# Scores of the first pair in two runs: tiles 0 to 7 as soon as they are turned, then tiles 8 to 12

## The chip, the cores and the metric

The kernel runs on one core of a Trainium2 chip. The metric is device time in microseconds (us). Three runs of the kernel before took 1295.37, 1295.41 and 1298.61 us, with a median of 1295.41 us. The profile is of one execution on that core, whose span from the first to the last instruction is 1291.8 us.

## The reference

The input x has 32 sequences of 64 tokens with 512 features, and each sequence has a context of 1601 rows of 512 features. Three layers follow one another, each added to x after a layer norm:

```
x = x + xattn(layernorm(x), ctx)     # attention over the context
x = x + attn(layernorm(x))           # gated recurrence over the 64 tokens
x = x + ffn(layernorm(x))            # 8 experts, two for each token
```

The change lies in the first layer:

```
Sim  = hc @ w1 + ctx @ w2 + (hc * w3) @ ctx.T + b   # scores, 64 x 1601 for a sequence
A    = softmax(Sim, axis=2)
hq   = A @ ctx                                      # values
Batt = softmax(max(Sim, axis=2), axis=1)
bar  = Batt @ hc
out  = concat(hc, hq, hc*hq, hc*bar) @ W_qv + b_qv
```

## The kernel before, in words

The attention layer works on 16 pairs of sequences. A pair fills the 128 partitions: 64 tokens of one sequence and 64 of the other. Its context is cut into 13 tiles of 128 rows, the last of 65. Tiles 0 to 5 (TWO = 6 of them, the buffers `ctx_two`, which for the even pairs lie in the buffer `x2`) are loaded together. Tiles 6 to 12 (`ctx_one`) are loaded in four parts: 6 and 7, 8 and 9, 10, and 11 with the tail 12 (`PARTS_ONE`).

Every engine has its own instruction stream, written out by hand, and takes it in order; semaphores join them. For each pair the work goes in these stages:

- VectorE (DVE) turns the context tiles in blocks of 32 by 32 into `ctxT` (line 648, and line 666 for the tail). `turn_part` does one of the four parts and counts up the semaphore `turned`; `turn_ahead` does pieces of the six tiles that are loaded together.
- ScalarE (ACT) makes the 16 blocks of the queries, `qr` (line 540; `qr` also lies in `x2`, so the profile and the listings of instructions below call it `x`), and counts them in `q_ready`.
- TensorE (PE) makes the scores (line 410). `scores` goes over 16 blocks of 32 features, four groups of 32 rows (`a`) and two sequences (`b`), which is 128 matmuls into the four banks of `S`. Each matmul has a row of 13 tiles of 32 columns (416), or 12 tiles (384) where the short tail ends. They appear in the trace as 256 matmuls and 256 weight loads, two of each for one matmul of the program.
- DVE takes the row maxima of `S` (lines 673 to 679) and the column `tcol` (line 747). ACT takes the exponentials (line 592). PE turns the probabilities in four groups (line 385), through two banks `T`; ACT and DVE copy them out to `probsT` (line 507). The first group is copied by DVE, groups 1 to 3 by ACT. Group 2 of the turning uses the bank that group 0 had, and waits for DVE's copy.
- PE multiplies the probabilities with the context (line 445, `values`), then come the products with `W_qv`.

From the second pair on the stages overlap: PE has the values and the products of one pair ahead of the scores of the next. The first pair has nothing ahead of it. There PE has the queries, then waits for `turned` to reach 4 (all four parts) and for `q_ready` (lines 477 and 478), and then computes all scores. Ahead of that, DVE turns tiles 6 and 7, then tiles 0 to 5 of the one sequence and of the other, does the small step of line 690, and then turns the parts 8 and 9, 10, and 11 with 12.

After the first pair's maxima and `tcol`, DVE's stream has a turn of the second pair's tiles 0 and 1 (`turn_ahead(f + 1, ..., loads, (0,))`, line 749), which waits for the load `ctx_two` of the second pair. The copy of the first group of probabilities (line 750) stands behind it in that stream. SyncE (SP) issues that load at the end of its opening list (line 266), behind the whole context of the first pair, a piece of x and 4 MB of weights.

Of the kernel before, what the change touches and what calls it, by code (L numbers as in the profile page):

```python
# [44 lines left out]
TWO = 6  # L45
TAIL_POS = 12
AV_ORDER = [*range(TWO, 13), *range(TWO)]
PARTS_ONE = [(6, 2, False), (8, 2, False), (10, 1, False), (11, 1, True)]
PART_ENDS = [1, 3, 4, 6]
AT_TILES = [(0, 4), (4, 3), (7, 3), (10, 3)]  # L50
AT_AFTER = [1, 3, 4, 4]
EXPS = 4
Q = 32
# [3 lines left out]
def turn_order(front, back):  # L57

    bank = ([], [])
    if back:  # L60
        bank[1].append("trow")
        bank[0].append("hqh")
    for q in range(len(AT_TILES) if front else 0):
        bank[(q + 1) % 2].append(f"probs{q}")
# [8 lines left out]
def turn(bank, name, p, step):  # L73


    if step == "first":
        return FIRST_TURNS[bank].index(name)
    order = LAST_TURNS if step == "last" else FULL_TURNS
    return len(FIRST_TURNS[bank]) + p * len(FULL_TURNS[bank]) + order[bank].index(name)


def before(p):

    return p - 1, "first" if isinstance(p, int) and p == 0 else "full"


def later(p, n):

    return not isinstance(p, int) or p >= n


def cross_attention(nc, sh, ident, x, ctx, w_sim, b_sim, W_qv, b_qv, x1, x1_last, x2, ahead, rows):
    D, C, JT, JMAIN, JTAIL, PAIRS = sh.D, sh.C, sh.JT, sh.JMAIN, sh.JTAIL, sh.PAIRS
    ONE = JT - TWO
    DB = D // Q
    sems = []

    with ExitStack() as stack:
        def sb(name, shape, dt=F32):
            return stack.enter_context(nc.sbuf_tensor(name, shape, dt))  # L100

        def sem(name):
            sems.append(nc.alloc_semaphore(name=name))
            return sems[-1]


        ctx_two = [[x2[:, b * TWO:(b + 1) * TWO, :] for b in range(2)], [sb(f"ctx_two{b}", [P, TWO, D]) for b in range(2)]]
        ctx_one = [sb(f"ctx_one{b}", [P, ONE, D]) for b in range(2)]
        qr = x2[:, 2 * TWO:2 * TWO + C, :].rearrange("p c (e i) -> p (c e) i", e=QUADS)
        w0, w3 = sb("w0", [P, C, D]), sb("w3", [P, C, D])  # L110

        ctxT = sb("ctxT", [P, JT, 2, DB, Q])
# [41 lines left out]
        S = stack.enter_context(nc.psum_tensor("S", [P, 4, 512], F32))  # L154
# [12 lines left out]
        ctx_one_in = [sem(f"ctx_one_in{i}") for i in range(len(PARTS_ONE))]  # L167
        tail_zero = sem("tail_zero")
        zero_set, zero_out = sem("zero_set"), sem("zero_out")
        turned = sem("turned")  # L170
        av_one = sem("av_one")
        x1_out = sem("x1_out")
        consts = sem("consts")
# [5 lines left out]
        q_full, q_ready = sem("q_full"), sem("q_ready")  # L179
# [4 lines left out]
        qk_done = sem("qk_done")  # L184
# [18 lines left out]
        def first(p):  # L203
            return isinstance(p, int) and p == 0
# [160 lines left out]
        def _(pe):  # L365
# [11 lines left out]
            def turn_probs(q, p, step):  # L377
                n0, n = AT_TILES[q]
                bank = (q + 1) % 2
                pe.wait_ge(exp_done, EXPS * (p + 1) + AT_AFTER[q])  # L380
                fill(bank, f"probs{q}", p, step)
                for i in range(n):
                    pos = AV_ORDER[n0 + i]
                    rows = tile_rows(pos)
                    last = pe.transpose(T[bank][0:rows, i * P:(i + 1) * P], probs[:, pos * P:pos * P + rows], ident[:])
                last.then_inc(t_full[bank], 1)
# [14 lines left out]
                    pe.matmul(S[:, e, :], spread[rows, :], hcT[fs][rows].rearrange("p c i -> p (c i)"),  # L401
                              start=True, stop=True).then_inc(q_full, 1)

            def scores():

                for k in range(DB):
                    for a in range(QUADS):
                        tiles = JT if a * Q < JTAIL else JT - 1
                        for b in range(2):
                            last = pe.matmul(S[64 * b:64 * b + 64, a, 0:tiles * Q], qr[a * Q:(a + 1) * Q, k, 64 * b:64 * b + 64],  # L410
                                             ctxT[a * Q:(a + 1) * Q, 0:tiles, b, k, :], start=(k == 0), stop=(k == DB - 1))
                return last

            def product(lhsT, w, chunks):
# [5 lines left out]
            def own_product(p, s, chunks):  # L420

                for c in chunks:
                    pe.wait_ge(wb_ready, 2 * (C * p + c + 1))
                    for b in range(2):
                        last = pe.matmul(Y[64 * b:64 * b + 64, :], hcT[s][:, c, 64 * b:64 * b + 64], wb[:, c % 2, b, :],  # L425
                                         start=c == 0, stop=False)
                    last.then_inc(wb_used, 1)

            def values(p, s, step):

                pe.wait_ge(hqh_ready, p)
                for n, pos in enumerate(AV_ORDER):
                    for q in range(len(AT_TILES)):
                        if AT_TILES[q][0] == n:
                            pe.wait_ge(t_free[(q + 1) % 2], turn((q + 1) % 2, f"probs{q}", *before(p)) + 1)
                    if n == 2 and step != "last":
                        spread_queries(p + 1, 1 - s)
                    if n == 1:
                        pe.wait_ge(tcol_ready, p + 1)
                        fill(1, "trow", p, step)  # L440
                        pe.transpose(T[1][0:1, 0:P], tcol[:], ident[:]).then_inc(t_full[1], 1)
                    for b in range(2):
                        rows = tile_rows(pos)
                        src, i = context(s, b, pos)
                        last = pe.matmul(O[64 * b:64 * b + 64, :], probsT[0:rows, n, 64 * b:64 * b + 64],  # L445
                                         src[0:rows, i, :], start=(n == 0), stop=(n == JT - 1))
                    if n in PART_ENDS:
                        last.then_inc(av_one, 1)
                    if n == 3:

                        pe.wait_ge(x1_ready, p)
                        pe.wait_ge(brow_ready, p + 1)
                        pe.matmul(Y[:, 0:P], ones1[:], brow[:], start=True, stop=True).then_inc(brow_full, 1)
                last.then_inc(av_done, 1)

            def body(p, s, step, loads):

                front, back = step != "last", step != "first"
                f, fs = p + 1, (1 - s) if back else 0
                half = C // 2  # L460
                if back:
                    values(p, s, step)
                    pe.wait_ge(hcb_step, p + 1)
                    own_product(p, s, (0,))
                    pe.wait_ge(hqh_ready, p + 1)
                    turn_tile(0, "hqh", tok_rows, p, step)
                    own_product(p, s, (1,))
                    if first(p):
                        pe.wait_ge(w12_in, 16)
                    pe.wait_ge(hqT_ready, p + 1)  # L470
                    product(hqT, 0, range(C))
                else:
                    pe.wait_ge(spread_ready, QUADS)
                    turn_tokens(f)
                    spread_queries(f, fs)
                if front:
                    pe.wait_ge(turned, len(PARTS_ONE) * (f + 1))
                    pe.wait_ge(q_ready, DB * (f + 1))
                    scores().then_inc(qk_done, 1)
                if back:  # L480
                    pe.wait_ge(t_free[0], turn(0, "hqh", p, step) + 1)
                    product(f3, C, range(half))
                    own_product(p, s, range(half, C))
                if front:
                    turn_probs(0, p, step)
                    turn_probs(1, p, step)
                if back:
                    product(f3, C, range(half, C)).then_inc(y_done, 1)
                if front:
                    turn_probs(2, p, step)  # L490
                    turn_probs(3, p, step)
                if loads is not None:
                    turn_tokens(f + 1)
# [6 lines left out]
        def drain_probs(eng, copy, q, p, step):  # L500

            bank = (q + 1) % 2
            n0, n = AT_TILES[q]
            eng.wait_ge(av_done, p + 1)
# [122 lines left out]
        def _(dve):  # L627
# [18 lines left out]
            def turn_tiles(pos, n, src, i, b):  # L646

                return dve.transpose(ctxT[:, pos:pos + n, b], src[:, i:i + n, :].rearrange("p t (k r) -> p t k r", r=Q))  # L648

            def turn_ahead(f, fs, loads, turns):  # L650

                if loads is not None:
                    dve.wait_ge(ctx_two_in[fs], 32 * (loads - 1 if fs == 0 else loads))
                    if later(f, 1):
                        dve.wait_ge(qk_done, f)
                for u in turns:
                    turn_tiles(u // 2 * 2, 2, ctx_two[fs][u % 2], u // 2 * 2, u % 2)

            def turn_part(f, i):

# [20 lines left out]
            def body(p, s, step, loads):  # L681
# [19 lines left out]
                if back and front:  # L701
                    turn_ahead(f, fs, None, (3,))
# [66 lines left out]
            turn_part(0, 0)  # L769
            for b in range(2):  # L770
                dve.wait_ge(first_two[b], 16)
                turn_ahead(0, 0, None, range(b, TWO, 2))
            bodies(dve, body)

    nc.clear_and_free_semaphores(sems)
# [1641 lines left out]
```

## Time and profile before

| | |
|---|---|
| median of three runs | 1295.41 us |
| span of the profiled execution | 1291.8 us |
| what lies around the span (1295.4 less 1291.8) | 3.6 us |
| PE busy | 1199.7 us, 93% of the span |
| DVE busy | 724.5 us, 56% |
| ACT busy | 451.4 us, 35% |
| first pair's scores on PE | 27.54 to 41.67 us |
| second pair's scores on PE | 69.29 to 80.71 us |

The profiled execution's own time is known as its span; the time beyond it is taken from the median. PE is the engine that is busy nearly always. At the start it is not: in the first fortieth of the span (32 us) it is busy for two tenths. Times in the rows below count from the first instruction. A matmul's end is modelled, so its start is the better mark.

### The profile page before, as it was taken

The page shows a single profiled execution, that of the slowest core. Times are in us where ns is not written, and L with a number is a line of the kernel's source. Part 1 is how long each engine was busy: PE and PEld are TensorE (multiplying, and loading weights), DVE is VectorE, ACT ScalarE, POOL GpSimd, SP SyncE. Part 2 cuts the span into 40 slices and gives each one's busy share as a digit, 9 for nine tenths or more (in the row PEclk, how much of TensorE's full clock was granted, in tenths as well). Part 3 has the DMA queues.
Part 4 walks back from the last instruction along what each step waited for, and adds up shares of the span by engine and source line. Part 5 has one row for each costly group of instructions (what it writes and reads, how often), then busy time and mean ns, then how long its engine had stood idle before and what let it go on. Part 6 is the DMA issues. An engine that isn't in the chain of part 4 may idle for free. (4 is left out here: it accounts for less than half of the span.)

```text
span 1291.8 us, 29814 instructions
## 1 busy us (share of the span) xinstructions
PE 1199.7 (93%) x10484; PEld 737.6 (57%) x10485; DVE 724.5 (56%) x1508; ACT 451.4 (35%) x1006; POOL 592.5 (46%) x641
## 2 busy tenths in 40 slices
PE   2899999999999999999989699996799999999993
PEld 1344444444444444444457477774688888888882
DVE  5555567655557755556379768887532232323235
ACT  3443445443445543445146234443112121111110
POOL 1113333223333222333059578886396665521972
PEclk9999999999999999999999799997899999999997
DMA  9645665455676555667365567642124344412556
GB/s 332 242 165 185 229 236 204 159 186 169 224 236 218 165 181 168 210 221 225 118 222 147 172 168 242 203 136 107 50 81 166 118 154 155 153 58 75 156 159 187
DMA packets 110308, 225.50 MB, mean 175 GB/s; under 512 B 10104, under 2 KB 46584, under 8 KB 106144
## 3 DMA queue, kind: packets, MB, share of 16 engines
q1 hardware_dynamic: 94032, 181.32, 42.2%
q0 software_dynamic: 10288, 33.57, 7.7%
q10 hardware_dynamic: 5920, 9.72, 2.4%
q8 instruction: 42, 0.69, 0.2%
q14 instruction: 26, 0.21, 0.1%
HBM read 178.95 MB, written 45.61 MB: 174 GB/s over the span
## 5 line engine op out<-in xcount | busy, mean ns | idle before, releaser
L340 POOL TENSOR_TENSOR wb<-wb,w 128x512 f32<-128x512 f32 x120 | 149.4, 1278 | 328.5 <-ACT wb L526 328.5
L410 PE MATMUL S<-ctxT,x 32*64 32x416 f32 (+1 forms) x4096 | 185.4, 511 | 13.3 <-DVE ctxT L666 13.3
L410 PEld LDWEIGHTS S<-ctxT,x 32*64 32x64 f32 x4096 | 108.9, 133 | 91.1 <-issue 44.0
L648 DVE STREAM_TRANSPOSE ctxT<-ctx_one 128x1024 f32<-128x1024 f32 (+1 forms) x128 | 115.0, 947 | 23.4 <-DMA ctx_one<-in_ctx_dram 23.3
L445 PE MATMUL O<-ctx_one,probsT 128*64 128x512 f32 (+1 forms) x448 | 110.4, 608 | 0.0
L540 ACT ACTIVATE x<-S,w2R,w3R 128x128 f32<-128x128 f32 x256 | 93.6, 492 | 19.2 <-PE S L401 19.2
L2059 POOL TENSOR_TENSOR w_low<-w_low,w_high 128x2048 fp32r<-128x2048 f32 x21 | 96.8, 4611 | 1.7
L2237 DVE TENSOR_TENSOR f_hL<-f_TH,f_hH 128x512 fp32r<-128x512 f32 x39 | 27.0, 692 | 116.8 <-ACT f_hH L2197 116.8
L2202 ACT ACTIVATE sg<-f_G 128x512 f32<-128x512 f32 x39 | 23.3, 598 | 194.3 <-PE f_G L2144 194.3
L526 ACT ACTIVATE wb<-w,hcb 128x512 f32<-128x512 f32 x120 | 77.6, 746 | 0.0
L1522 PE MATMUL Pb<-w_high 128*32 128x128 f32 x2016 | 69.8, 280 | 6.4 <-DVE w_high L1813 6.3
L592 ACT ACTIVATE ctxT<-S,nmx 128x768 f32<-128x768 f32 (+1 forms) x64 | 37.2, 593 | 104.8 <-DVE nmx L679 104.8
L673 DVE TENSOR_REDUCE mx<-S 128x1 f32<-128x832 f32 x16 | 16.4, 1025 | 91.9 <-PE S L410 91.9
L2142 PE MATMUL f_Dn<-w_high,f_hH 128*128 x156 | 64.8, 415 | 1.9 <-DVE f_hL L2237 1.6
L634 DVE BATCH_NORM_STATS2 stats<-x_sb 128x6 f32<-128x512 f32 x16 | 11.1, 692 | 96.3 <-DMA x_sb<-in_x_dram 96.3
L425 PE MATMUL Y<-wb,hcT 128*64 128x512 f32 x256 | 64.7, 605 | 0.0
L2142 PE MATMUL f_U<-w_high,f_xH 128*128 x156 | 64.3, 412 | 0.0
L1522 PEld LDWEIGHTS Pb<-w_high 128*32 128x32 f32 x2016 | 52.3, 111 | 20.7 <-DVE w_high L1813 17.3
L2142 PE MATMUL f_G<-w_high,f_xH 128*128 x156 | 61.6, 395 | 1.6 <-DVE f_xL L2231 1.6
L417 PE MATMUL Y<-w,f 128*128 128x512 f32 x128 | 61.8, 606 | 0.0
L519 ACT ACTIVATE tok_rows<-x_sb,nr,rstd 128x512 f32<-128x512 f32 x16 | 13.0, 813 | 139.0 <-POOL nr L333 139.0
L2144 PE MATMUL f_G<-w_high,f_xL 128*128 x156 | 61.5, 394 | 0.0
(294 smaller groups left out, 2582.5 us busy)
## 6 DMA issues: line engine op xcount, KB each, us to landing
ctx_one<-in_ctx_dram SPq DMA_DIRECT2D x64, 512.0 KB, 4.6
x<-in_ctx_dram SPq DMA_DIRECT2D x16, 1536.0 KB, 9.5
ctx_two<-in_ctx_dram SPq DMA_DIRECT2D x16, 1536.0 KB
ctx_one<-in_ctx_dram SPq DMA_DIRECT2D x64, 256.0 KB, 5.3
w_low<-_L_ffn_gate_up_proj_dram POOLq DMA_DIRECT2D x10, 1024.0 KB, 7.8
f_xt<-routed_x SPq DMA_DIRECT2D x39, 256.0 KB, 2.7
routed_y<-f_yt SPq DMA_DIRECT2D x39, 256.0 KB, 2.0
routed_y<-zero SPq DMA_DIRECT2D x24, 256.0 KB, 10.4
```

The source lines that it names most:

```text
L340: pool.tensor_tensor(wb[:, slot, b], wb[:, slot, b], w0[:, c], ALU.add).then_inc(wb_ready, 1)
L410: last = pe.matmul(S[64 * b:64 * b + 64, a, 0:tiles * Q], qr[a * Q:(a + 1) * Q, k, 64 * b:64 * b + 64], ctxT[a * Q:(a + 1) * Q, 0:tiles, b ...
L417: last = pe.matmul(Y[:], lhsT[:, c, :], w12[:, w + c, :], start=False, stop=(w > 0 and c == C - 1))
L425: last = pe.matmul(Y[64 * b:64 * b + 64, :], hcT[s][:, c, 64 * b:64 * b + 64], wb[:, c % 2, b, :], start=c == 0, stop=False)
L445: last = pe.matmul(O[64 * b:64 * b + 64, :], probsT[0:rows, n, 64 * b:64 * b + 64], src[0:rows, i, :], start=(n == 0), stop=(n == JT - 1))
L526: act.activation(wb[:, c % 2, b], w3[:, c], ACT.Copy, scale=hcb[:, c, b:b + 1]).then_inc(wb_step, 1)
L540: act.activation(qr[:, k, :], S[:, e, c * P:(c + 1) * P], ACT.Identity, scale=w3R[:, k:k + 1], bias=w2R[:, k:k + 1]).then_inc(q_ready, 1)
L648: return dve.transpose(ctxT[:, pos:pos + n, b], src[:, i:i + n, :].rearrange("p t (k r) -> p t k r", r=Q))
L1522: last = pe.matmul(Pb[o * B:(o + 1) * B, 0:P], src[:, c, prev, :], WrT[:, c, o * P:(o + 1) * P], start=(c == 0), stop=(c == C - 1))
L2059: pool.tensor_tensor(low, low.bitcast(F32), high[:, e % SLOTS, part].bitcast(F32), ALU.subtract).then_inc(w_parts, 1)
L2142: pe.matmul(bank[:], aH[:, c, :], high[:, slot, part, c, :], start=(c == 0), stop=False)
L2144: last = pe.matmul(bank[:], aL[:, c, :], high[:, slot, part, c, :], start=False, stop=(c == C - 1))
```

## The change

`scores` takes two new arguments, the first tile and the end, and computes those tiles only. In the first step PE waits for the queries, for the first part (tiles 6 and 7) and for a new semaphore `two_turned`, which the last turn of tiles 0 to 5 counts up. Then it computes tiles 0 to 7 (`EARLY` = 8) for all 16 blocks of features. Then it waits for all four parts, and computes tiles 8 to 12 for all 16 blocks. `qk_done` follows the second run. The other 15 pairs are computed as before.

```
+EARLY = TWO + PARTS_ONE[0][1]
...
+            def scores(t0=0, t1=JT):
 
                 for k in range(DB):
                     for a in range(QUADS):
-                        tiles = JT if a * Q < JTAIL else JT - 1
+                        end = t1 if a * Q < JTAIL else min(t1, JT - 1)
                         for b in range(2):
-                            last = pe.matmul(S[64 * b:64 * b + 64, a, 0:tiles * Q], qr[a * Q:(a + 1) * Q, k, 64 * b:64 * b + 64],
-                                             ctxT[a * Q:(a + 1) * Q, 0:tiles, b, k, :], start=(k == 0), stop=(k == DB - 1))
+                            last = pe.matmul(S[64 * b:64 * b + 64, a, t0 * Q:end * Q], qr[a * Q:(a + 1) * Q, k, 64 * b:64 * b + 64],
+                                             ctxT[a * Q:(a + 1) * Q, t0:end, b, k, :], start=(k == 0), stop=(k == DB - 1))
...
-                if front:
+                if step == "first":
+                    pe.wait_ge(q_ready, DB)
+                    pe.wait_ge(turned, 1)
+                    pe.wait_ge(two_turned, 1)
+                    scores(0, EARLY)
+                    pe.wait_ge(turned, len(PARTS_ONE))
+                    scores(EARLY, JT).then_inc(qk_done, 1)
+                elif front:
...
                 dve.wait_ge(first_two[b], 16)
-                turn_ahead(0, 0, None, range(b, TWO, 2))
+                last = turn_ahead(0, 0, None, range(b, TWO, 2))
+            last.then_inc(two_turned, 1)
```

PE's stream before, from the spread of the queries over the first pair's scores to the first turn of the probabilities (`x` is `qr`, and the names in brackets are the semaphores waited for):

```order
L401 MATMUL S<-hcT,spread 128x512 x3
L410 MATMUL S<-ctxT,x 64x416 [waits q_ready,turned]
L410 MATMUL S<-ctxT,x 64x416 x5
L410 MATMUL S<-ctxT,x 64x384 x2
...
L385 MATMUL T<-ident,ctxT 128x128 [waits t_free1,exp_done]
```

PE's stream at the same place now (the lines of this file are one further on):

```order
L402 MATMUL S<-hcT,spread 128x512 x3
L411 MATMUL S<-ctxT,x 64x256 [waits two_turned,turned,q_ready]
L411 MATMUL S<-ctxT,x 64x256 x127
L411 MATMUL S<-ctxT,x 64x160 [waits turned]
L411 MATMUL S<-ctxT,x 64x160 x5
L411 MATMUL S<-ctxT,x 64x128 x2
...
L386 MATMUL T<-ident,ctxT 128x128 [waits t_free1,exp_done]
```

The 128 matmuls of 416 or 384 columns have become 128 of 256 columns and 128 of 160 or 128, with a wait between them.

DVE's stream before, from the last small steps on the first pair's maxima to the sum of the exponentials (`ctx_two` is the second pair's context):

```order
L679 TENSOR_SCALAR nmx<-mx 128x1 [waits mx_done]
L747 TENSOR_SCALAR tcol<-mx,s,bsim_b 128x1 [waits s1_ready]
L648 STREAM_TRANSPOSE ctxT<-ctx_two 128x2x512 [waits qk_done,ctx_two_in1]
L507 COPY probsT<-T 128x512 [waits t_full1,av_done]
L752 TENSOR_REDUCE zsum<-z 128x1 [waits exp_done]
```

DVE's stream at the same place now:

```order
L688 TENSOR_SCALAR nmx<-mx 128x1 [waits mx_done]
L756 TENSOR_SCALAR tcol<-mx,s,bsim_b 128x1 [waits s1_ready]
L656 STREAM_TRANSPOSE ctxT<-ctx_two 128x2x512 [waits qk_done,ctx_two_in1]
L515 COPY probsT<-T 128x512 [waits t_full1,av_done]
L761 TENSOR_REDUCE zsum<-z 128x1 [waits exp_done]
```

Nothing moved on DVE here; only the line numbers differ.

## Rows read from the trace of the kernel before

**Rows 1.** Busy time of each engine in one stretch, 50 to 500 us.

```profile
core 0: us, PE busy (x) PEld busy (x) DVE busy (x) ACT busy (x) POOL busy (x), PEclk, DMA share, GB/s
50.00:500.00 450.00, 449.94 (x4361) 196.47 (x4363) 278.56 (x467) 201.53 (x480) 143.18 (x132) 1.00 0.59 202
```

**Rows 2.** Timeline to the first scores: start, us, instruction, [idle before <- releaser].

```profile
14.29 5.70 ACT L540 ACTIVATE x<-S,w2R,w3R 128x128 f32<-128x128 f32 x16 [2.16 <-PE S L401]
17.12 3.50 DVE L648 STREAM_TRANSPOSE ctxT<-x 128x1024 f32<-128x1024 f32 x3 [1.52 <-DMA x<-in_ctx_dram]
24.42 3.42 SPq L241 DMA_DIRECT2D ctx_two<-in_ctx_dram  x2
26.23 1.26 DVE L666 STREAM_TRANSPOSE ctxT<-ctx_one 96x512 f32<-96x512 f32 x2
27.54 14.13 PE L410 MATMUL S<-ctxT,x 32*64 32x416 f32 x256 [13.27 <-DVE ctxT L666]
```

**Rows 3.** Timeline from the end of the first scores to the probabilities.

```profile
41.80 1.02 DVE L673 TENSOR_REDUCE mx<-S 128x1 f32<-128x832 f32 x1 [13.24 <-PE S L410]
44.05 0.27 DVE L747 TENSOR_SCALAR tcol<-mx,s,bsim_b 128x1 f32<-128x1 f32 x1
44.17 0.90 ACT L592 ACTIVATE ctxT<-S,nmx 128x768 f32<-128x768 f32 x1 [13.79 <-DVE nmx L679]
45.16 1.25 DVE L648 STREAM_TRANSPOSE ctxT<-ctx_two 128x1024 f32<-128x1024 f32 x1 [0.84 <-DMA ctx_two<-in_ctx_dram]
45.22 1.09 PE L385 MATMUL T<-ident,ctxT 128*128 128x128 f32 x7 [3.55 <-ACT ctxT L592]
46.33 0.65 DVE L507 COPY probsT<-T 128x512 f32<-128x512 f32 x1
46.72 0.28 ACT L509 COPY probsT<-T 65x128 f32<-65x128 f32 x1
47.13 1.51 PE L385 MATMUL T<-ident,ctxT 128*128 128x128 f32 x6 [0.82 <-DVE probsT L507]
49.42 1.41 PE L445 MATMUL O<-ctx_one,probsT 128*64 128x512 f32 x4
```

**Rows 4.** Busy time, clock and DMA in stretches of one us around the landing.

```profile
41.00:42.00 1.00, 0.67 (x14) 0.00 (x0) 0.20 (x1) 0.00 (x0) 0.00 (x0) 1.00 0.99 418
42.00:43.00 1.00, 0.00 (x0) 0.00 (x0) 1.00 (x2) 0.00 (x0) 0.00 (x0) 1.00 0.39 152
43.00:44.00 1.00, 0.00 (x0) 0.00 (x0) 0.93 (x4) 0.00 (x0) 0.00 (x0) 1.00 0.12 37
44.00:45.00 1.00, 0.00 (x0) 0.00 (x0) 0.32 (x2) 0.83 (x2) 0.00 (x0) 1.00 0.06 25
45.00:46.00 1.00, 0.79 (x6) 0.67 (x7) 0.84 (x1) 1.00 (x7) 0.00 (x0) 1.00 0.00 0
```

**Rows 5.** Timeline of PE's weight loads in the first scores.

```profile
28.92 0.33 PEld L410 LDWEIGHTS S<-ctxT,x 32*64 32x64 f32 x8 [0.37 <-issue]
29.56 0.38 PEld L410 LDWEIGHTS S<-ctxT,x 32*64 32x64 f32 x8 [0.32 <-issue]
34.51 0.50 PEld L410 LDWEIGHTS S<-ctxT,x 32*64 32x64 f32 x16 [0.17 <-issue]
35.21 0.50 PEld L410 LDWEIGHTS S<-ctxT,x 32*64 32x64 f32 x16 [0.20 <-issue]
```

**Rows 6.** Busy time and clock in longer stretches (columns as in rows 1).

```profile
27.54:33.20 5.66, 5.66 (x72) 3.53 (x80) 0.92 (x4) 0.81 (x1) 0.74 (x2) 1.00 1.03 384
69.29:80.71 11.42, 11.42 (x258) 6.80 (x257) 1.09 (x4) 0.81 (x1) 2.46 (x4) 1.00 0.34 140
46.87:50.07 3.20, 2.94 (x12) 2.29 (x14) 3.17 (x7) 1.62 (x4) 0.00 (x0) 0.50 0.00 0
```

**Rows 7.** DMA queues from 26 to 46 us: packets, MB, share of 16 engines.

```profile
q8 instruction: 2, 0.03, 0.7%
```

More of the change, by code:

```diff
@@ L169, in cross_attention @@
         zero_set, zero_out = sem("zero_set"), sem("zero_out")
-        turned = sem("turned")
+        turned, two_turned = sem("turned"), sem("two_turned")
         av_one = sem("av_one")
@@ L402, in spread_queries @@
                               start=True, stop=True).then_inc(q_full, 1)
-            def scores():
+            def scores(t0=0, t1=JT):
                 for k in range(DB):
                     for a in range(QUADS):
-                        tiles = JT if a * Q < JTAIL else JT - 1
+                        end = t1 if a * Q < JTAIL else min(t1, JT - 1)
                         for b in range(2):
-                            last = pe.matmul(S[64 * b:64 * b + 64, a, 0:tiles * Q], qr[a * Q:(a + 1) * Q, k, 64 * b:64 * b + 64],
-                                             ctxT[a * Q:(a + 1) * Q, 0:tiles, b, k, :], start=(k == 0), stop=(k == DB - 1))
+                            last = pe.matmul(S[64 * b:64 * b + 64, a, t0 * Q:end * Q], qr[a * Q:(a + 1) * Q, k, 64 * b:64 * b + 64],
+                                             ctxT[a * Q:(a + 1) * Q, t0:end, b, k, :], start=(k == 0), stop=(k == DB - 1))
                 return last
@@ L656, in turn_ahead @@
                 for u in turns:
-                    turn_tiles(u // 2 * 2, 2, ctx_two[fs][u % 2], u // 2 * 2, u % 2)
+                    last = turn_tiles(u // 2 * 2, 2, ctx_two[fs][u % 2], u // 2 * 2, u % 2)
+                return last
             def turn_part(f, i):
```

## The prediction

> **What bounds the kernel now.** I read busy time by stretch first. From 50 to 500 us PE is busy for 449.94 of 450 us [rows 1], so nothing inside the attention loop can hide behind another engine, and a microsecond won or lost before PE's values of the first pair is carried through to the end of that stage. I then read the timeline of the opening, the only place where PE waits long in this stage and the only place that the change touches.
>
> PE starts the first scores at 27.54, after 13.27 us idle, when DVE has turned the tail tile (26.23 + 1.26 = 27.49); they last 14.13 us, to 41.67 [rows 2]. Then DVE takes maxima and `tcol`, which ends at 44.05 + 0.27 = 44.32. And there stands the row on which everything hangs: DVE's next instruction, a turn of the second pair's tiles, starts only at 45.16, after 0.84 us idle that ended with the landing of `ctx_two` [rows 3]. Behind it in DVE's stream is the copy of the first group of probabilities (46.33 to 46.98), and at 47.13 PE turns the third group, released by that copy [rows 3]. So the chain into the values runs through a transfer, not through the scores.
>
> Last I looked at whether that transfer could be early. SP issues it from 24.42 to 27.84 [rows 2]. The DMA engines move 418 GB/s at a share of 0.99 at 41 to 42 us, then fall to 0.39, 0.12 and 0.06, and are empty from 45 [rows 4]. The queue drains at 44 to 45, and it is full until about 42.
>
> **The change part by part.** The sum is made against the profiled span of 1291.8 us; the median of the runs is 3.6 us longer, which I take as unchanged.
>
> *The early start.* Run 1 needs the queries (14.29 + 5.70 = 19.99) and the turned tiles 0 to 7 (17.12 + 3.50 = 20.62) [rows 2]. Before, PE followed DVE by 0.05 us, so run 1 starts at 20.67 instead of 27.54. The new semaphore rides on a turn that is there already: nothing. The new wait on PE holds only work that stood behind a later wait before: nothing.
>
> *Run 1, 128 matmuls of 256 columns.* The speed is not the same throughout. In the first stretch of the scores 8 loads come every 0.64 us (29.56 − 28.92), later 16 come every 0.70 us (35.21 − 34.51) [rows 5]; the slow stretch is 27.54 to 33.20, 72 matmuls in 5.66 us [rows 6]. The second pair's 256 take 11.42 us, all at the later speed [rows 6]. I call a group of 8 in the trace a step; the scores are 32 steps. A slow step is 0.64 us, a fast one 11.42 / 32 = 0.357. The mean width is 408 columns (three matmuls of 416 to one of 384), so by columns 256 make a slow step 0.64 × 256 / 408 = 0.40 and a fast one 0.224. All fast is 32 × 0.224 = 7.2 us, all slow 12.8. I take the same slow time as before, 5.66 us: 14 slow steps and 18 × 0.224 = 4.0, together 9.7, which ends at 30.3 (27.9 to 33.5). DVE has turned the rest at 27.49, so the second wait is free even at the early end.
>
> *Run 2, 128 matmuls of 160 or 128 columns.* Before shows no such narrow ones. By columns a fast step is 0.357 × 160 / 416 = 0.137, in all 4.4 us. But every matmul loads its weights again, and 16 loads keep the load path busy for 0.50 us [rows 5]: 16 × 0.50 = 8.0 us if that limits. The number of loads is what does not shrink, so I take 8.0. The scores then end at 38.3 (between 27.9 + 4.4 = 32.3 and 33.5 + 8.0 = 41.5), 3.4 us before 41.67.
>
> *What becomes of the 3.4 us.* From the end of the scores to the end of `tcol` DVE takes 44.32 − 41.67 = 2.65 us, so now it is through at 40.95. ACT's exponentials and its copy of group 1 (44.17 to 47.00 [rows 3]) move ahead by as much, and PE's first 7 turns as well. DVE then waits for `ctx_two`. SP's list and the gates of its waits are the same, so the landing stays, the turn starts at 45.16 and the copy ends at 46.98. The 0.84 us wait grows to 45.16 − 40.95 = 4.2 us. PE's turn of group 2 starts at 47.13 as before, and so does all that follows. The cover under which the whole gain vanishes is this transfer. Sum: 0 us at the span's end, **1291.8 + 3.6 = 1295.4 us**. For the lead to be lost whole, the scores need only end before 45.16 − 2.65 = 42.51; both ends of the estimate are.
>
> *PE's clock.* The granted clock is 0.50 from 46.87 to 50.07, the lower level of 1.2 GHz, after PE had been idle but for 7 turns since 41.67, and it is back at 2.4 GHz while PE works on [rows 3, 6]. With the change PE pauses longer before 47.13. But the stretch at the lower level is already there with the old pause, and PE resumes at the same moment, so I cost this at 0. The other end: a second such stretch of 3.20 us, of which half is lost, 1.6 us; or none, 1.6 us won.
>
> The Trainium skill, "TensorE: Matmul & The Clock Gate", section "HAM oscillation — how this bites in real kernels", says that a pause in the matmuls sends the clock to half and that the rise is paid again afterwards, which speaks against any change that lengthens a pause. By that rule the price is paid once in either kernel; the trace agrees with the fall after the pause (0.50 at 46.87).
>
> *Instructions.* PE gets 128 more matmuls, which the trace would show as 512 records. Two instruction packets came between 26 and 46 us, and took 0.7% of 16 engines over 20 us, 2.24 us together or 1.1 each [rows 7]. They pass through the engines that carry `ctx_two`. More of them can make a straggler of one engine and move the landing by nothing, or by 1.1 to 2.2 us. I take nothing, since 16 engines share them.
>
> The Trainium skill, "Runtime: NRT & Kernel Launch", section "Instruction fetch mechanics", says that engines refill their instruction memory by DMA in blocks of 256 instructions. By that, 512 more would be two more blocks, as an estimate; no row of before shows them.
>
> **The rivals.**
>
> *Faster, the transfer is no limit.* If `ctx_two` landed by 40.95, all 3.4 us would come through: 1292.0 (up to 1286.0 with the early end, 32.3). For it speaks that the wait was only 0.84 us in one execution, and that most of the traffic is over by 42.5. Against it speaks that the queue is full until 42 [rows 4]. A landing at 42.5 would give 44.32 − 42.5 = 1.8 us: 1293.6.
>
> *Slower by 10 us, issue is the limit.* If the slow step at the start is not set by columns but by how fast instructions come, it stays 0.64 us however narrow: run 1 takes 32 × 0.64 = 20.5 and ends at 41.1, and run 2 at the old fast step takes 11.4 and ends at 52.5. DVE would reach the turn at 55.2, 10.0 us after 45.16: 1305.4. It decides from a scores' end later than 42.51. For it: the gaps before those loads are put down to issue [rows 5]. Against it: the slow step takes close to twice the fast one, as the clock's two levels do.
>
> *Slower by 1 to 2 us, the landing is moved by instruction packets:* 1296.5 to 1297.6.
>
> *Slower by 1.6 us, the lower clock lasts longer:* 1297.0. For it the longer pause; against it that PE resumes at the same time.
>
> *The change does not do what it says,* PE finding another wait ahead of run 1: the scores end as before and the time is 1295.4 again, which time alone can't tell from the forecast.
>
> **How the numbers follow.** Forecast, the gain lost behind the transfer: 0.76 (with the last rival in it). Transfer no limit, in part or whole: 0.08, of which 0.03 gains more than 0.3%. Instruction packets: 0.07. Clock: 0.05. Issue: 0.04. What a measurement of this kernel tells from no change is about 0.3%, 3.9 us: under 1291.5 is faster, over 1299.3 slower. Faster 0.03, same 0.93, slower 0.04. The range reaches to the landing at 42.5 and a little beyond on the one side, and to two instruction packets on the other: 1293.0 to 1297.8.
>
> **What would show it.** In the profile after: line 411's matmuls start near 20.7 in two groups, and end between 32 and 42; the load path is near busy all through the second; DVE's turn of `ctx_two` starts at 45 or so with a wait of some 4 us on DMA in front (0.84 before); PE's turn of group 2 at 47.1, and the values at 49.4 (49.42 before [rows 3]). A turn of `ctx_two` before 44.3 would make the forecast wrong on the fast side; scores ending past 42.5, or a landing past 46, on the slow side.

## The result and the profile after

The change made the kernel slightly slower. The median is 1297.99 us over 20 runs, against 1296.32 us for the kernel before over 20 runs. The ratio is 1.0017 with a 95% interval of 1.0011 to 1.0024, which is +2.2 us (1.4 to 3.1) on 1296. (The two medians lie 1.7 us apart; here and below, gains and losses are taken from the ratio.) So it is within the 0.3% that the prediction called "same", but it is a loss that can be measured, and 0.2 us outside the predicted range of 1293.0 to 1297.8.

PE's timeline of the changed kernel in the opening (start, us, instruction, [idle before <- releaser]); its last row is the start of the second pair's scores:

```profile
20.67 8.11 PE L411 MATMUL S<-ctxT,x 32*64 32x256 f32 x207 [6.20 <-DVE ctxT L656]
29.73 2.90 PE L411 MATMUL S<-ctxT,x 32*64 32x256 f32 x128 [0.96 <-issue]
35.93 3.88 PE L411 MATMUL S<-ctxT,x 32*64 32x128 f32 x128 [3.30 <-issue]
41.86 1.50 PE L411 MATMUL S<-ctxT,x 32*64 32x128 f32 x49 [2.05 <-issue]
46.85 1.75 PE L386 MATMUL T<-ident,ctxT 128*128 128x128 f32 x7 [3.49 <-ACT ctxT L600]
48.91 1.51 PE L386 MATMUL T<-ident,ctxT 128*128 128x128 f32 x6 [0.30 <-DVE probsT L515]
51.21 1.74 PE L446 MATMUL O<-ctx_one,probsT 128*64 128x512 f32 x4
...
71.41 11.42 PE L411 MATMUL S<-ctxT,x 32*64 32x416 f32 x256
```

Run 1 starts at 20.67, where the prediction had it. But the 512 records of the scores do not come in two groups, as the code has them. They come in four, cut after 207, 128 and 128 records: pauses of 0.96, 3.30 and 2.05 us, in all 6.3 us, in which PE waited for nothing that the profile shows ("issue"). A record is one matmul instruction of the trace; each comes with a weight load of its own. The cuts do not fall where the code waits; that would be after 256. The scores end at 41.86 + 1.50 = 43.36, later than the 41.67 of before [rows 2]. DVE at the place that decides, and ACT's first exponential:

```profile
43.44 1.02 DVE L682 TENSOR_REDUCE mx<-S 128x1 f32<-128x832 f32 x1 [14.80 <-PE S L411]
45.69 0.27 DVE L756 TENSOR_SCALAR tcol<-mx,s,bsim_b 128x1 f32<-128x1 f32 x1
45.81 0.90 ACT L600 ACTIVATE ctxT<-S,nmx 128x768 f32<-128x768 f32 x1 [15.36 <-DVE nmx L688]
45.87 1.23 DVE L656 STREAM_TRANSPOSE ctxT<-ctx_two 128x1024 f32<-128x1024 f32 x1
48.07 0.69 DVE L515 COPY probsT<-T 128x512 f32<-128x512 f32 x1 [0.97 <-PE T L386]
```

The turn of `ctx_two` has no wait in front of it any more: where before it stood 0.84 us for the transfer [rows 3], now `tcol` is the later one. Of the 1.69 us by which the scores end later, 0.71 us reach this turn (45.87 against 45.16). But the copy behind it is 1.74 us later (48.07 against 46.33), because it now waits 0.97 us for PE's turn of the first probabilities. That turn waits for exponentials that are 1.64 us late (45.81 against 44.17 [rows 3]), and takes 1.75 us instead of 1.09, at a granted clock of 0.50. The busy time and the clock of three stretches of the changed kernel:

```profile
core 0: us, PE busy (x) PEld busy (x) DVE busy (x) ACT busy (x) POOL busy (x), PEclk, DMA share, GB/s
32.63:35.93 3.30, 0.00 (x1) 0.00 (x0) 0.00 (x0) 0.00 (x0) 0.00 (x0) 0.94 1.10 423
35.53:38.94 3.41, 3.01 (x94) 2.99 (x99) 0.00 (x0) 0.00 (x0) 0.00 (x0) 0.50 1.00 419
42.35:52.59 10.24, 6.45 (x59) 4.16 (x40) 7.37 (x14) 4.48 (x13) 0.00 (x0) 0.50 0.05 18
```

In the longest pause no engine does anything, while the DMA is full. The clock falls to its lower level of 1.2 GHz just before that pause ends, at 35.53, is back at 38.94, and falls again from 42.35 to 52.59. Before, there was one such stretch of 3.20 us [rows 6].

Step by step, after less before: end of the scores +1.69, turn of `ctx_two` +0.71, PE's third group of probabilities +1.78 (48.91 against 47.13), values +1.79 (51.21 against 49.42), second pair's scores **+2.12** (71.41 against 69.29 [rows 6]). From there PE is busy nearly all the time (449.77 of the 450 us from 50 to 500, 449.94 before [rows 1]), and the lead or lag is carried on. That +2.12 agrees with the timed runs (+1.4 to +3.1). The two profiled spans differ by more, 1297.2 against 1291.8, but single runs of the kernel before lie between 1293.5 and 1298.6, and its profiled execution was one of the short ones.

### The profile page after: what moved, and what is told of

It is laid out like the page before. It is cut to its first block and busy times, and to the rows that moved or that the text cites. A ratio compares the mean times of both kernels' runs of the same rounds, so it can differ in the third digit from the quotient of the medians.

```text
span 1297.2 us, 30326 instructions
## 1 busy us (share of the span) xinstructions
PE 1206.9 (93%) x10740; PEld 747.3 (58%) x10741; DVE 724.9 (56%) x1508; ACT 451.1 (35%) x1006; POOL 592.5 (46%) x641
## 5 line engine op out<-in xcount | busy, mean ns | idle before, releaser
L411 PE MATMUL S<-ctxT,x 32*64 32x416 f32 (+3 forms) x4352 | 188.5, 494 | 12.7 <-issue 6.5
L411 PEld LDWEIGHTS S<-ctxT,x 32*64 32x64 f32 x4352 | 115.2, 135 | 87.6 <-issue 47.7
L682 DVE TENSOR_REDUCE mx<-S 128x1 f32<-128x832 f32 x16 | 16.4, 1024 | 96.8 <-PE S L411 96.8
L1532 PEld LDWEIGHTS Pb<-w_high 128*32 128x32 f32 x2016 | 52.8, 112 | 20.7 <-DVE w_high L1823 17.3
L2153 PE MATMUL f_G<-w_low,f_xH 128*128 x156 | 61.7, 395 | 0.0
L2261 DVE COPY f_yt<-f_Dn 128x512 f32<-128x512 f32 x39 | 27.0, 691 | 62.1 <-PE f_Dn L2154 62.1
```

What stands on the lines that cost most here:

```text
L411: last = pe.matmul(S[64 * b:64 * b + 64, a, t0 * Q:end * Q], qr[a * Q:(a + 1) * Q, k, 64 * b:64 * b + 64], ctxT[a * Q:(a + 1) * Q, t0:end, ...
L1532: last = pe.matmul(Pb[o * B:(o + 1) * B, 0:P], src[:, c, prev, :], WrT[:, c, o * P:(o + 1) * P], start=(c == 0), stop=(c == C - 1))
L2153: pe.matmul(bank[:], aH[:, c, :], ex.low[:, slot, part, c, :], start=False, stop=False)
```

## The experiments

The theory: PE runs out of instructions. The second set of 128 matmuls doubles what PE has to fetch for the first scores, and the instruction packets come too slowly through DMA engines that are full with the first loads. In the changed kernel there are four of them from 26 to 46 us where before there were two [rows 7]:

```profile
q8 instruction: 4, 0.07, 1.4%
```

The first three lie one each in the stretches from 27.2 to 28.3, 33.3 to 34.5 and 39.4 to 40.7 us, and there is none in between:

```profile
q8 instruction: 1, 0.02, 5.1%
q8 instruction: 1, 0.02, 5.5%
q8 instruction: 1, 0.02, 5.1%
```

PE starts again at 29.73, 35.93 and 41.86, each time 1.2 to 1.4 us behind the end of such a stretch, so every pause ends behind a packet. They come some 6.1 us apart. In the kernel before they are as far apart (one from 36.0 to 37.3, the next from 42.0 to 43.4 us), and PE does not pause: there 128 records last 11.42 / 2 = 5.7 us at the later speed [rows 6], where the narrow ones here last 2.90.

The rivals: the pauses belong to the narrow matmuls or to a wait; a block takes its 6 us whatever the DMA does; and the one from the prediction, that the landing of `ctx_two` is what bounds. Each ratio is against runs of the kernel before that were made beside that version, so the time of before differs a little from case to case. The start of the second pair's scores in the one profile of each kernel is the mark for what the opening gave (before: 69.29). It is a rough mark: the same 256 records of the first scores took 14.13, 12.74 and 13.63 us in the profiles of the kernel before and of its two versions below.

**Loads out of the way.** SP gets `sp.wait_ge(qk_done, 1)` ahead of the weights and `ctx_two`; else the changed kernel.

> The changed kernel, but SP issues the 4 MB of weights and the second pair's ctx_two only when the first pair's scores are done, so that the DMA engines are nearly empty from about 25 us on. Theory (PE runs out of instructions, because the blocks of the q8 instruction queue come only every 6.1 us behind a full DMA): the pauses of 0.96, 3.30 and 2.05 us put down to issue shrink to under 1 us in all, the instruction packets follow one another in under 4 us, and the scores end between 34 and 39 us instead of 43.4. Rival (a block of instructions takes about 6 us whatever the DMA does, or the pauses come from a wait or from the narrow matmuls themselves): the pauses stay and the scores end at 43 to 44 us. The whole time is of no use here: ctx_two lands some 17 us behind the scores, so the kernel is slower by 5 to 12 us by either.

One run: 1307.76 us; `ctx_two` now lands far behind the scores, so this time says nothing of the pauses. PE's matmuls and the weight loads in the middle:

```profile
20.60 12.21 PE L412 MATMUL S<-ctxT,x 32*64 32x256 f32 x463 [6.04 <-DVE ctxT L657]
33.85 1.07 PE L412 MATMUL S<-ctxT,x 32*64 32x128 f32 x49 [1.04 <-issue]
...
30.39 2.15 PEld L412 LDWEIGHTS S<-ctxT,x 32*64 32x64 f32 x128 [0.18 <-issue]
```

From 24 to 36.2 us the instruction queue has four packets:

```profile
q8 instruction: 4, 0.07, 2.1%
```

They lie 3.5 us apart (there is one in each of the stretches from 24.3, 27.8, 31.3 and 34.8 us). The scores end at 34.92 instead of 43.36, with one pause of 1.04 us. Nothing on PE was changed, so neither the narrow matmuls nor the waits make the pauses by themselves, and a block does not take 6 us by itself. The pauses fell to 1.04 where "under 1" was expected.

**The doubled instructions without the early start.** Both runs wait for all four parts.

```
                     pe.wait_ge(q_ready, DB)
-                    pe.wait_ge(turned, 1)
                     pe.wait_ge(two_turned, 1)
+                    pe.wait_ge(turned, len(PARTS_ONE))
                     scores(0, EARLY)
-                    pe.wait_ge(turned, len(PARTS_ONE))
                     scores(EARLY, JT).then_inc(qk_done, 1)
```

> The changed kernel with both runs of scores behind the wait for all four parts, so that they start at 27.5 as before: the doubled instructions alone, without the early start. Theory (instructions): the same pauses come 6 to 7 us later than in the changed kernel, 3 to 6 us of them in all before the DMA empties at 44, and the scores end at 46 to 49 us. Rival (the pauses come from the early start, from DVE still turning tiles or from the second wait): no pause, and the scores end at 41.7 to 45.3 us by columns and weight loads. Whole time, by the scores' end less the 0.84 us of cover: 1300 to 1304 by the theory, 1296 to 1299 by the rival.

One run: 1304.71 us, just over the end of what the theory gave. PE:

```profile
27.84 7.23 PE L411 MATMUL S<-ctxT,x 32*64 32x256 f32 x207 [13.19 <-DVE ctxT L674]
36.91 2.90 PE L411 MATMUL S<-ctxT,x 32*64 32x256 f32 x128 [1.85 <-issue]
43.12 3.47 PE L411 MATMUL S<-ctxT,x 32*64 32x128 f32 x128 [3.31 <-issue]
46.87 1.46 PE L411 MATMUL S<-ctxT,x 32*64 32x128 f32 x49 [0.27 <-issue]
```

The cuts lie after the same records, 207, 128 and 128, though everything starts 7.2 us later: where they fall goes by the count, not by the time, the wait or DVE. And within this one kernel the restarts are 6.2 us apart while the DMA is full (36.91 to 43.12), and 3.75 once it has emptied (to 46.87). The scores end at 48.33; the doubled instructions alone cost 6.7 us there against the 41.67 of before, 5.4 of it in the three pauses.

**Half of the early work.** The early run takes blocks of features 0 to 7 only; the others come for all tiles at once. `scores` gets the first and the end block, and only the first matmul of a bank has `start`, so that the columns of the two runs can be open together.

```
-                    scores(0, EARLY)
+                    scores(0, EARLY, 0, 8)
                     pe.wait_ge(turned, len(PARTS_ONE))
-                    scores(EARLY, JT).then_inc(qk_done, 1)
+                    scores(EARLY, JT, 0, 8)
+                    scores(0, JT, 8, DB).then_inc(qk_done, 1)
```

> The early run takes only 8 of the 16 blocks of features (tiles 0 to 7), then come those blocks for tiles 8 to 12, then the other 8 blocks for all 13 tiles: 192 matmuls of the program instead of 256 (128 before). Theory (instructions): one block of instructions less, pauses of 2 to 5 us in all instead of 6.3, the scores end at 37 to 39.5 us, and the landing of ctx_two then is the last to come, so that DVE's turn starts at 44.5 to 45.5 behind a wait, and the time is that of before within 1 us. Rival (it is the second run's narrow matmuls, not the count): about half of the changed kernel's loss stays, +0.8 us against before.

1295.02 us against 1296.26 (20 and more runs of before, 11 of this), ratio 0.9996 (0.9987 to 1.0005): the time of before, as the theory had it. PE's four groups, and DVE's turn:

```profile
20.88 6.67 PE L411 MATMUL S<-ctxT,x 32*64 32x256 f32 x128 [6.42 <-DVE ctxT L657]
27.87 1.60 PE L411 MATMUL S<-ctxT,x 32*64 32x160 f32 x79 [0.32 <-DVE ctxT L676]
30.76 4.56 PE L411 MATMUL S<-ctxT,x 32*64 32x128 f32 x128 [1.28 <-issue]
37.79 2.47 PE L411 MATMUL S<-ctxT,x 32*64 32x384 f32 x49 [2.47 <-issue]
...
45.01 1.25 DVE L657 STREAM_TRANSPOSE ctxT<-ctx_two 128x1024 f32<-128x1024 f32 x1 [2.20 <-DMA ctx_two<-in_ctx_dram]
```

128 + 79 are 207 again, and then 128. Two pauses, 3.75 us in all, are left, the scores end at 40.26 (37 to 39.5 was expected), and now DVE waits 2.20 us for `ctx_two` and turns at 45.01. Here one sees the prediction's mechanism at work: 1.4 us gained on the scores come out as nothing, because the landing is next.

**The landing alone.** In the changed kernel `ctx_two` goes ahead of the weights.

```
+            load_two(1, 1)
             sp.dma_start(w0[:], w_rows[:, 0:C, :]).then_inc(wqv_in, 16)
             sp.dma_start(w3[:], w_rows[:, 3 * C:4 * C, :]).then_inc(wqv_in, 16)
-            load_two(1, 1)
+            sp.dma_start(w12[:], w_rows[:, C:3 * C, :]).then_inc(w12_in, 16)
```

(The load of `w12`, which stood first, stands last.)

> The changed kernel with the second pair's ctx_two issued ahead of the 4 MB of weights, so that it lands some 10 us earlier, at about 34 us. Theory (in the changed kernel the scores end last, held up by instructions): nothing is gained, the time is that of the changed kernel, 1.0 to 2.5 us over before. Rival (the landing of ctx_two is what bounds, as the prediction had it): the early start now comes through, DVE's turn starts several us earlier and the time falls below before by 1 to 3 us.

1298.09 us, ratio 1.0017 (1.0008 to 1.0026), the changed kernel's. The pauses are there again (1.28, 3.31, 1.65 us), the scores end at 44.23. In the changed kernel the landing does not bound; the rival from the prediction falls.

The same on the kernel before:

> The kernel before (one run of scores) with the second pair's ctx_two issued ahead of the 4 MB of weights: the landing alone, without the early start. Theory (after the landing, the copy of the first probabilities waits for PE's turn of them): the 0.84 us wait of DVE on the transfer goes, the copy moves from 46.33 to about 46.0 us, and the time falls by 0.2 to 0.6 us, which this measurement can hardly tell from nothing. Rival (the wait was worth its whole 0.84 us, or the weights then come late at 57 us): -0.8 us, or slower by 1 us or more.

1295.06 us against 1295.96, ratio 0.9993 (0.9984 to 1.0001): no difference that can be told, as expected. Its profile is another matter:

```profile
27.71 12.74 PE L410 MATMUL S<-ctxT,x 32*64 32x416 f32 x256 [12.94 <-DVE ctxT L666]
...
45.17 0.69 DVE L507 COPY probsT<-T 128x512 f32<-128x512 f32 x1 [0.93 <-PE T L385]
...
67.48 11.42 PE L410 MATMUL S<-ctxT,x 32*64 32x416 f32 x256
```

The scores were 1.4 us shorter in this execution, the copy came at 45.17 (46.0 was expected), and the second pair's scores start 1.8 us ahead of before. So a lead of that size in one profile can come without a gain that the timed runs can tell.

**The bounds taken away, the landing first.** Half of the early work, with `ctx_two` first:

> The early run of 8 of the 16 blocks of features, with ctx_two ahead of the weights; the DMA stays full. Theory (two bounds, instructions and the landing): the scores end at 39 to 40.5 us as in the half early run alone, DVE no longer waits for the transfer, PE's turn of the third group starts at about 45.6 instead of 46.98 us, and the time is 1.0 to 2.0 us under before. Rival (the landing does not bound there): no difference to the half early run, within 0.5 us.

1292.37 us, ratio 0.9967 (0.9955 to 0.9979), which is −4.3 us (−5.8 to −2.7). The scores end at 40.47, DVE has no wait, and PE's third group starts earlier:

```profile
42.93 1.23 DVE L657 STREAM_TRANSPOSE ctxT<-ctx_two 128x1024 f32<-128x1024 f32 x1
45.98 1.51 PE L386 MATMUL T<-ident,ctxT 128*128 128x128 f32 x6 [0.30 <-DVE probsT L516]
```

The second pair's scores start at 67.39, 1.9 us ahead of before, no more than in the version before this one (67.48), so the profiles do not tell these two apart. The timed runs do: their intervals lie apart from that of the half version alone (0.9987 to 1.0005) and from that of the landing alone (0.9984 to 1.0001). That the landing bounds the half version is shown by these and by DVE's wait of 2.20 us, which is gone: taking it away gains, where on the kernel before no gain could be told. The size is more than was expected (1 to 2 us), and its one profile shows less than the timed runs; where the rest comes from is open.

Then the weights wait for `qk_done` as well, with `ctx_two` first, on the changed kernel:

```
+            load_two(1, 1)
+            sp.wait_ge(qk_done, 1)
             sp.dma_start(w0[:], w_rows[:, 0:C, :]).then_inc(wqv_in, 16)
...
```

(The load of `w12` again stands last, behind `w3`.)

> The changed kernel with ctx_two issued first and the 4 MB of weights issued only when the first scores are done, so that the DMA engines are empty from about 32 us to the end of the scores. Theory (the changed kernel is held up by instruction blocks behind a full DMA, and behind that by the landing): the first pause stays at about 1 us, the next ones shrink to under 2 us in all, the scores end at 36.5 to 39 us, the weights land before 52 us where they are needed, and the time is 3 to 5 us under before. Rival (the weights come late): the products wait for them at 52 to 60 us, and the time is that of before or slower.

1293.78 us, ratio 0.9982 (0.9972 to 0.9991). All 256 matmuls are there, and the change now wins 2.3 us (1.2 to 3.6). PE:

```profile
20.92 7.54 PE L412 MATMUL S<-ctxT,x 32*64 32x256 f32 x207 [6.35 <-DVE ctxT L657]
29.98 2.90 PE L412 MATMUL S<-ctxT,x 32*64 32x256 f32 x128 [1.52 <-issue]
33.72 2.42 PE L412 MATMUL S<-ctxT,x 32*64 32x128 f32 x128 [0.84 <-issue]
37.19 1.06 PE L412 MATMUL S<-ctxT,x 32*64 32x128 f32 x49 [1.04 <-issue]
```

The restarts are 3.7 and 3.5 us apart, the scores end at 38.25, 5.1 us ahead of the changed kernel. The gain is less than the 3 to 5 us expected: the second pair's scores start 2.6 us early, not 3.4 as the scores ended. The clock is at the lower level for 6.8 us behind them (0.50 from 41.5 to 48.3; 3.20 us before [rows 6]), which goes that way, but its share was not measured.

With half of the early work:

> As the last one, with the early run of 8 of the 16 blocks: 192 matmuls of the program. Theory: one block of instructions less, one pause of about 1 us, the scores end at 35.5 to 38 us, and the time is 3.5 to 6 us under before, equal to or up to 1.5 us better than with all 16 blocks early. Rival (the count of instructions does not matter once the DMA is empty, and the full early run has less left to do behind the last tile): the full early run is better by 1 us.

1291.56 us against 1295.96, ratio **0.9959** (0.9945 to 0.9972), the fastest of all: 5.3 us (3.6 to 7.1) under before. Its interval overlaps that of the half version with `ctx_two` first (0.9955 to 0.9979), so what the gate adds there cannot be told. One pause of 0.40 us is left, the scores end at 36.62:

```profile
20.81 6.26 PE L412 MATMUL S<-ctxT,x 32*64 32x256 f32 x128 [6.27 <-DVE ctxT L658]
27.86 1.61 PE L412 MATMUL S<-ctxT,x 32*64 32x160 f32 x79 [0.80 <-DVE ctxT L677]
29.87 6.75 PE L412 MATMUL S<-ctxT,x 32*64 32x128 f32 x177 [0.40 <-issue]
...
65.44 11.42 PE L412 MATMUL S<-ctxT,x 32*64 32x416 f32 x256 [0.43 <-DVE ctxT L677]
```

**Two controls.** The gated loads without the early start, on the kernel before:

> The kernel before (one run of scores, no early start) with ctx_two first and the weights issued only behind the first scores: the loads of the gated versions alone. Theory (the gain of the gated versions is the early start, set free): the scores start at 27.5 and end at 40.5 to 42 us as before, DVE does not wait for ctx_two, and the time is 0 to 1.2 us under before, as with ctx_two ahead alone. Rival (the empty DMA is what speeds the scores up, early start or not): the scores end before 40 us and the time is 3 us or more under before.

1295.07 us against 1296.27, ratio 0.9991 (0.9980 to 1.0001): nothing that can be told. The scores last 13.63 us and end at 41.21, and the second pair's start at 70.02, not ahead of before. So the empty DMA as such gives nothing that can be told, and the gain of the gated half version, whose interval lies clear of this one, is the early start, set free. For the full early run the two intervals overlap (0.9972 to 0.9991 and 0.9980 to 1.0001); there only the profiles speak for it (66.67 against 70.02).

And a quarter of the early work, gated:

> As the gated version with 8 of 16 blocks early, but 4 of 16 blocks: 160 matmuls of the program. Theory (early work counts, instructions cost): no pause over 0.5 us put down to issue, but only 3 to 4 us of work ahead of the last tile, so PE waits for DVE from about 24 to 27.5 us; the scores end at 37.5 to 40 us and the time is 2 to 4 us under before, 0.5 to 2 us behind the version with 8 blocks. Rival (fewer instructions are worth more than early work): it is better than the version with 8 blocks by 0.5 us or more.

1293.61 us, ratio 0.9978 (0.9969 to 0.9987). No pause is put down to issue any more, but PE stands 3.47 us between its two groups until DVE has turned the tail, and the scores end at 38.96. It lies behind the half version, gated, as expected, though the intervals just overlap:

```profile
20.64 3.47 PE L412 MATMUL S<-ctxT,x 32*64 32x256 f32 x64 [6.16 <-DVE ctxT L658]
27.59 11.37 PE L412 MATMUL S<-ctxT,x 32*64 32x160 f32 x256 [3.47 <-DVE ctxT L677]
```

The end of the scores and the mark, in us, from one profile each:

| kernel | matmuls | pauses on issue | scores end | 2nd pair's scores | ratio to before |
|---|---|---|---|---|---|
| before | 128 | none | 41.67 | 69.29 | 1 |
| after | 256 | 6.3 | 43.36 | 71.41 | 1.0017 |
| before, `ctx_two` first | 128 | none | 40.45 | 67.48 | 0.9993 |
| before, gated | 128 | none | 41.21 | 70.02 | 0.9991 |
| half early | 192 | 3.8 | 40.26 | 69.56 | 0.9996 |
| after, `ctx_two` first | 256 | 6.2 | 44.23 | 71.65 | 1.0017 |
| half early, `ctx_two` first | 192 | 2.5 | 40.47 | 67.39 | 0.9967 |
| after, gated | 256 | 3.4 | 38.25 | 66.67 | 0.9982 |
| quarter early, gated | 160 | none | 38.96 | 66.46 | 0.9978 |
| half early, gated | 192 | 0.4 | 36.62 | 65.44 | 0.9959 |

## Why the prediction was wrong

*The early start*: right. 20.67 was worked out, 20.67 came.

*Run 1 and run 2*: wrong, and this is the step that failed. They were priced by columns, by weight loads and by the clock, 17.7 us in all; they took 22.7 (20.67 to 43.36). Without the 6.3 us of pauses it would have been 16.4. The supply of instructions was not in the sum. The rows of before could have told of it: two packets from 26 to 46 us [rows 7], for 256 records of matmuls that had 14.1 us to run [rows 2]. The prediction's term *Instructions* took them as traffic that might delay `ctx_two`, at nothing, not as what PE lives on: it asked how much of the DMA they take, not how long PE can wait for the next. That is 7.1 us for 128 records in the first scores, against packets some 6.1 us apart; halve the time of a record, and PE has to wait. The Trainium skill says in "Runtime: NRT & Kernel Launch", section "Instruction fetch mechanics", that the cost of crossing a block's boundary is mostly hidden; here it was not, with pauses of 0.96, 3.30 and 2.05 us, and the measurement decides. The Trainium skill's blocks of 256 instructions, in the same section, agree with the cuts: 128 matmul records with their 128 weight loads lie between two pauses.

*The weight loads*: mis-sized. 8.0 us were taken for run 2, as 16 loads kept the load path busy for 0.50 us [rows 5]. In the version with the DMA loads out of the way 128 weight loads took 2.15 us, 16 in 0.27, so run 2 could go by its columns there, near the lower end of 4.4 us. The busy time in the row of before was a path that had time, not its pace.

*The landing*: right as a mechanism, but it never got its turn. The point from which the lead is lost was given as 42.51 us for the end of the scores; they ended 0.85 us past it, and the wait went from 0.84 to nothing instead of to 4.2. With half of the early work the wait is there, 2.20 us, and the gain of the scores was hidden whole. The rival that more instruction packets move the landing falls: with one packet more than before the turn started at 45.01 there, against 45.16, and in the changed kernel, with two more, the DMA is empty from 44 us on.

*The clock*: costed at 0, on the ground that PE resumes at the same moment. It resumed later, and pauses in the middle of the scores came on top: 3.4 and 10.2 us at the lower level instead of 3.2. The first turns of the probabilities, at 1.75 instead of 1.09 us, are one place where it entered the chain. Its whole price was not measured apart from the pauses.

*The rival "issue is the limit"*: the nearest to what happened, at 0.04. Its place was wrong, though. I put the limit into the slow step at the start, 0.64 us however narrow. That step did shrink with the columns: the first 128 records of the half version, 16 steps, took 6.67 us, 0.42 each, where 0.40 was worked out. That it is the lower clock is not shown, as the rows read a granted clock of 1.00 there. The limit is further back, in the fetch.

*The base*: the runs of before have a median of 1296.32 over 20, not 1295.41 over 3, and what lies around the span is 1.8 us (1298.98 against 1297.2 for the profiled run of after; 1.7 to 3.1 in the runs on record), not 3.6. The profiled execution of before was thus a run of some 1293.5 to 1294.9 us. A range put around a median of three of a kernel whose runs spread over 5 us was too narrow by that alone: as far around 1296.3 it would have taken in 1298.0. That would not have saved the account. The scores ended 5.1 us later than the 38.3 worked out, and that the time came so near is luck: 3.4 us of this only used up a gain that the prediction held for lost, and half of the rest went into DVE's old wait of 0.84 us.

## What to carry to other kernels

To split a stretch of short instructions in two is not free even where the engine has time: look at the instruction queue's packets and at PE's gaps put down to issue, and ask how long one block lasts and how long the next one takes while the DMA is full. Loads that are needed late can be issued late; here, with `ctx_two` first in both, that freed the instruction fetch and turned the same early start from +2.2 to −2.3 us. Half of the early run, with fewer instructions, came out at −5.3 us. And when a gain is hidden behind a transfer, check first that the engine reaches the transfer at all.

## What the runs showed of the hardware

PE's instruction packets share the DMA engines with the data. With the DMA full PE's restarts lay 5.9 to 7.0 us apart, with it empty 3.5 to 3.75 us, though a packet itself takes about 1.1 us [rows 7]. In the changed kernel at least 1.2 us of this lay between the end of a packet and the restart; where the rest goes, and whether the wait is for the DMA engines or for the memory behind them, was not seen. Where PE paused with the DMA full, the first pause came after 207 records of the scores, whether they started at 20.7 or at 27.8 us, and the next ones 128 records on. With the loads out of the way from the start, the only pause came after 463, which is 207 and two times 128.

In the pause of 3.30 us in the middle of the scores the clock fell to the lower level (0.50 from 35.53), so that stall was paid twice. That does not go by the length of the pause alone: with half of the early work the clock stayed at 1.00 behind a pause of 2.47 us (37.79 to 40.26), and with `ctx_two` first as well it was down to 0.59 on average behind one of 1.93 us (36.40 to 40.47).
